# One tile's routed copy moved ahead of the absorption on ScalarE, and a Sinkhorn lead that differs by quarter

### What does this kernel compute?

```
# layer 0: x += ffn0(cond0(x))
h        = x @ W[condition]                        # per batch entry, over the 32 sequence places
xn       = h * rsqrt(mean(h*h))
H_res    = sinkhorn_log(xn @ W_res.T + base, 50 iterations, tau 0.1)   # 4 x 4 for each row
H_pre, H_post = softmax(xn @ W_pre.T + base), softmax(xn @ W_post.T + base)
H_res    = (1 - g) * I + g * H_res
y        = (sum_n h[n] * H_pre[n]) @ W_branch      # 4 streams of 128
x       += H_res @ h + outer(H_post, y)
# layer 1: x += ffn1(x @ w_eff.T)
u        = x @ w_eff.T                             # quantised weight plus LoRA
shared   = relu(u @ up_w)**2 @ down_w              # 512 -> 1024 -> 512
routed   = ((u @ fc1_w) @ expert_w * (sum of the two largest of u @ gate_w)) @ fc2_w
x       += layernorm(shared + routed) * gamma + beta
```

### Which lines change?

On ScalarE, `sink_absorb` moves from behind the routed copy of the group's tile 1 to behind that of tile 2, and the normalisation of each tile moves one tile on. The square sums of tile 1 and tile 5 now stand behind the normalisation of the tile before them. On VectorE the lead becomes 0, 2 and 3 units for quarters 0, 1 and 2 (the last entry is not used) in place of 3 everywhere; the units left over are worked between `add_routed` of tile 0 and the absorption, and the three units ahead of quarter 0 go away there. VectorE's four quarters are written out; its hardware loop over the first two goes. The other engines keep theirs.

```diff
-        ADV = 3
+        ADV = (0, 2, 3, 0)
...
-                        if j in (1, 2):
+                        if j == 1:
                             squares(q, t - 1)
-                            normalise(q, t - 1)
-                        if more and (g, j) == (0, 1):
-                            sink_absorb(q + 1)
+                        if j == 2:
+                            normalise(q, t - 2)
+                            if more and g == 0:
+                                sink_absorb(q + 1)
+                            squares(q, t - 1)
+                        if j == 3:
+                            normalise(q, t - 2)
...
-                early(ADV, GT)
-                routing(q, 0)
-                early(ADV + 1, GT + 1)
-                early(ADV + 2, GT + 2)
-                early(ADV + 3, GT + 3)
+                for t in range(GT):
+                    early(ADV[q] + t, GT + t)
+                    if t == 0:
+                        routing(q, 0)
                 add_routed(q, 0)
                 if more:
                     softmaxes(q + 1)
-                if more:
-                    units(q + 1, ADV + 4, ABSORB - ADV - 4)
+                    units(q + 1, ADV[q] + GT, ABSORB - ADV[q] - GT)
                     absorb(q + 1)
...
                 if prepares:
-                    units(q + 2, 0, 1)
-                    units(q + 2, 1, 1)
+                    units(q + 2, 0, 2)
                 add_routed(q, GT + 2)
                 if prepares:
-                    units(q + 2, 2, 1)
+                    units(q + 2, 2, ADV[q + 1] - 2)
                 add_routed(q, GT + 3)
...
-            units(1, 0, ADV)
-            with dve.Fori(0, NQ - 2) as q:
-                quarter(q, q % 2, True, True)
-            quarter(NQ - 2, (NQ - 2) % 2, True, False)
-            quarter(NQ - 1, (NQ - 1) % 2, False, False)
+            for q in range(NQ):
+                quarter(q, q % 2, q < NQ - 1, q < NQ - 2)
```

### Where does the old version spend its time?

How to read it: one execution, slowest core, us unless ns; L and a number is a source line. 1 busy time by engine, 2 the same in 40 slices (tenths; PEclk the granted TensorE clock), 3 DMA queues, 4 the chain that set the end, 5 groups by cost and what they waited for, 6 DMA issues and landing times.

```text
span 820.8 us, 12991 instructions
## 1 busy us (share of the span) xinstructions
PE 713.8 (87%) x2810; PEld 470.7 (57%) x2810; DVE 628.3 (77%) x3109; ACT 288.0 (35%) x571; POOL 375.8 (46%) x466
## 2 busy tenths in 40 slices
PE   5796989116895999999969999999799999999994
PEld 2773447105652676657645767566457656656751
DVE  7899999999999979687999697889996964800000
ACT  2161336113301453535214436252135225225421
POOL 3114347027203872249337731484368358434633
PEclk9997999656996999999989999999899999999998
DMA  8303015000003111011011110120001112000001
GB/s 240 119 2 102 0 47 185 0 0 2 0 2 97 46 34 32 2 39 65 0 64 65 39 39 0 39 65 1 13 2 51 40 38 65 1 13 14 27 13 38
DMA packets 20191, 33.71 MB, mean 41 GB/s; under 512 B 3976, under 2 KB 5128, under 8 KB 20128
## 3 DMA queue, kind: packets, MB, share of 16 engines
q1 hardware_dynamic: 20128, 33.06, 12.1%
HBM read 24.66 MB, written 8.39 MB: 40 GB/s over the span
## 4 chain that ended last, share of the span: by engine, by line
PE 47%; DVE 29%; issue 15%; POOL 4%; DVEq 2%; ACT 2%; DMA 0%; POOLq 0%; ACTq 0%
PE sb L526 20%; PE rb L526 11%; PE ub L526 9%; DVE x L1154 5%; PE tb L526 4%; DVE uv L1184 3%; DVE red L1183 3%; DVE uv L1179 3%; DVE red L1177 2%; DVE kt L1181 2%; DVE kt L1175 2%; PE ub L668 1%; DVEq L1191 1%; POOL z L425 1%; DVE lz L1127 1%
## 5 line engine op out<-in xcount | busy, mean ns | idle before, releaser
L526 PE MATMUL sb<-dn,rT 128*128 128x512 f32 x512 | 231.8, 597 | 4.5 <-DVE z L1260 4.5
L526 PEld LDWEIGHTS sb<-dn,rT 128*128 128x128 f32 x512 | 95.6, 191 | 102.1 <-issue 94.7
L1154 DVE SCALAR_TENSOR_TENSOR x<-h,coef,x 128x128 f32<-128x128 f32 x448 | 148.4, 383 | 0.7 <-issue 0.3
L361 POOL TENSOR_TENSOR held<-none 128x1 f32<-128x1 f32 x68 | 14.9, 219 | 269.5 <-ACT junk L884 189.4
L1260 DVE SCALAR_TENSOR_TENSOR z<-sb,rts 128x512 f32<-128x512 f32 x32 | 22.0, 686 | 99.5 <-issue 68.3
L1183 DVE TENSOR_REDUCE red<-kt 128x16 f32<-128x64 f32 (+1 forms) x356 | 82.2, 267 | 1.6 <-DVE red L1183 0.4
L439 POOL TENSOR_TENSOR x1T_lo<-hT,x1T_hi 128x512 fp32r<-128x512 f32 x32 | 46.7, 1460 | 77.6 <-ACT hT L764 77.6
L526 PE MATMUL ub<-x1T_hi,w_hi 128*128 128x512 f32 x256 | 72.9, 407 | 1.6 <-ACT rT L899 0.9
L1184 DVE RECIPROCAL uv<-red 128x16 f32<-128x16 f32 (+1 forms) x356 | 71.9, 239 | 1.2
L1179 DVE RECIPROCAL uv<-red 128x16 f32<-128x16 f32 (+1 forms) x356 | 72.0, 239 | 0.9 <-DVE red L1177 0.4
L526 PE MATMUL ub<-x1T_hi,w_lo 128*128 128x512 f32 x256 | 71.3, 401 | 0.0
(11 more groups left out here) (196 smaller groups left out, 1247.1 us busy)
## 6 DMA issues: line engine op xcount, KB each, us to landing
xin<-in_x_dram SPq DMA_DIRECT2D x32, 256.0 KB, 4.5
x<-in_x_dram SPq DMA_DIRECT2D x32, 256.0 KB, 2.7
out_dram<-x SPq DMA_DIRECT2D x32, 256.0 KB, 2.0
dn<-in_L_ffn_up_w_dram SPq DMA_DIRECT2D x1, 2048.0 KB, 9.6
dn<-in_L_ffn_down_w_dram SPq DMA_DIRECT2D x1, 2048.0 KB, 10.6
h<-in_L_cond_weight_dram SPq DMA_DIRECT2D x1, 1024.0 KB, 8.4
z<-in_L_ffn_fc_w_dram SPq DMA_DIRECT2D x2, 512.0 KB, 7.2
rT<-in_L_cond_weights_dram SPq DMA_DIRECT2D x4, 64.0 KB, 4.3
```

Of the source, the lines that this page charges most:

```text
L526: return nc.tensor.matmul(o, lhsT=l, rhs=r, start=start, stop=stop)
L1154: v.scalar_tensor_tensor(xs, src, c, xs, ALU.mult, ALU.add).then_inc(mix, 1)
```

### How fast was the old version?

| | |
|---|---|
| median of 3 runs | 824.74 us (823.85 to 824.79) |
| the profiled execution | 822.52 us |
| its span | 820.8 us, 12,991 instructions |
| PE busy | 713.8 us (87%) |
| DVE busy | 628.3 us (77%) |
| POOL busy | 375.8 us (46%) |
| ACT busy | 288.0 us (35%) |
| chain that ended last | PE 47%, DVE 29%, issue 15%, POOL 4% |

### What was predicted before the run?

The prediction took TensorE to bound the kernel from the first up product on. Its terms, 3 + 0.5 + 4 less about 0.7, summed to 6.8 us off, for 818.0 us, range 814.0 to 822.0.

### Faster or slower?

New time over old: 0.9884, so faster.

| | before | after |
|---|---|---|
| median | 824.76 us (823.85 to 828.05) | 814.97 us (812.80 to 817.36) |
| ratio | | 0.9884, 95% interval 0.9860 to 0.9908 |
| profiled execution, its span | 822.52, 820.8 us | 817.25, 815.5 us |
| instructions in the span | 12,991 | 11,733 |
| PE, DVE, POOL, ACT busy | 713.8, 628.3, 375.8, 288.0 us | 714.6, 621.9, 376.9, 287.1 us |

The account below looks back on a forecast made before the run.

Parts of the forecast that it names:

- The wait goes, but not all of it comes back: TensorE's 16.8 us wait for the routed copy in quarters 0 to 2 goes; add_routed of tile 1 becomes the limit.
- Quarter 0, about 3 us, less 0.7 for contention: Quarter 0: early add ends a 4.5 us wait, TensorE gains about 3 us; mixing contending with GpSimd costs about 0.7.
- Quarter 2, 3.5 to 4.5 us: Quarter 2: with the lead unchanged, TensorE gains 3.5 to 4.5 us.
- Quarter 1, 0 to 1 us: Quarter 1: add_routed of tile 1 comes 2.8 us later relative to TensorE, eating nearly all of 6.6; gain 0 to 1.
- GpSimd as the second limit: GpSimd's work behind tile 1's square sums ends 11 to 12 us after the add, holding back the next up product.
- The sum: Gains of quarters 0, 1 and 2: 3 + 0.5 + 4, less about 0.7 for contention, 6.8 us.
- The lead by quarter: VectorE: quarter 0's three units move behind the mixing, ending a 4.5 us wait; quarter 1's extra unit before the absorption costs 5.2.

### Why was the prediction right, and where its terms were off?

The main cause of the gain is the place of the absorption in ScalarE's program. ScalarE takes its instructions in order; the copy of the routed product of tile 2 stood behind a Ln and an Exp that wait for VectorE, and TensorE waited 5.68, 6.61 and 4.55 us for that copy in quarters 0, 1 and 2. With the absorption put behind the copy and nothing else changed, the kernel took 813.9 us against 823.7, and the quarters lost 10.2 us; with all of ScalarE's part it took 813.1 and they lost 11.4. With VectorE's part alone it took 823.8: nothing. The Trainium skill ("PSUM — Partial Sum Buffer", section "Engine vs sequencer instructions") says that ScalarE's queue is strictly first in, first out; the traces agree, the copy starting at 426.11 us, right behind the Exp of 425.89, though its input had been complete since 418.5.

Of the 9.66 us that the quarters lost, 3.2 are a stretch of products in quarters 0 and 1 that ran at TensorE's lower clock before the change and at the full clock after it; the forecast has no term for it. The other 6.5 alone would give some 818 us (an estimate, 824.8 less 6.5), inside the range too; that they come so near to the forecast's 6.8 is in part luck, as errors of quarters 0 and 1 nearly cancel.

Point by point:

- **The wait goes, but not all of it comes back.** Right. The three waits for the copy, 16.8 us, turned into waits for `add_routed` of tile 1, which the shared product of tile 3 needs: 15.46, 4.73 and 1.79 us after the change. The forecast named this limit and why (it comes behind the absorption and one more unit on VectorE).
- **The clock behind that wait.** The forecast put it at nothing. Behind the waits of 15.46 and 4.73 us TensorE's clock was at its lower level (granted clock 0.58 from 434.90 to 440.20). From its start to the next up product the shared product of tile 3 took 11.01 us in quarter 0 (271.04 to 282.05) and 10.98 in quarter 1 (434.93 to 445.91), where it had taken 8.69 in quarter 0 before (269.64 to 278.33): 2.3 us of each gain lost.
- **Quarter 0, about 3 us, less 0.7 for contention.** The number was met (2.24), its make-up not. `add_routed` of tile 1 hardly moved (74.75 us from the stage's start against 73.59), since the three units moved from ahead of the mixing to ahead of the absorption, and stayed ahead of this add. That is why this wait is the longest and why the early start of the mixing bought nothing. The mixing itself, now beside GpSimd, kept VectorE busy for 21.31 us where it had taken 18.86. The shared product of tile 3 then started 2.96 us earlier (75.44 against 78.40), as forecast; the clock behind the wait took 2.3 of that and left 0.6, and the later stretch at the full clock gave 1.6.
- **Quarter 2, 3.5 to 4.5 us.** Right: 4.39. The lead is 3 as before, and the wait left is 1.79 us, with the full clock behind it.
- **Quarter 1, 0 to 1 us.** This step failed; it gained 3.03. The limit was the one named, and two sizes were off. First, `add_routed` of tile 1 was to come 2.8 us later relative to TensorE (a unit of 5.2 more, the loop turn of 2.4 less), and it came 0.67 later. The loop turn gave 2.56 (45.50 to 42.94 us from the last add of quarter 0 to the first of quarter 1). But from the first add to the second it took 18.04 us in place of 14.81, 3.2 more and not 5.2. The two additions of the absorption had run beside GpSimd's work at 0.58 and 1.37 us; coming later they ran alone at 0.29 each, and from the start of the first to the Exp behind them 0.66 us went in place of 2.01, 1.35 less. The rest is in the units: the two ahead of the absorption took 10.33 us together where the one had taken 5.55. With the slack of about 4.4 us that `add_routed` had before, the shared product of tile 3 started 3.7 us earlier; 2.3 of these went to the lower clock behind the wait, and 1.45 were left when the next up product began. Second, the other 1.6 are the later stretch, and no part of the forecast.
- **The stretch at the full clock.** Before the change the up products right behind TensorE's transposes of the gates, some 34 us behind the wait for the copy, ran at a granted clock of 0.51 in quarter 1 (461.30 to 464.70) and 0.56 in quarter 0 (294.50 to 297.80); after it they ran at 1.00. With only the absorption's place changed they were at the lower clock still, and with all of ScalarE's part at the full one; with the quarters written out and the lead 3 besides, at the full one in quarter 0 and at the lower one in quarter 1. Why the clock fell there in some of these runs and not in others stays open.
- **GpSimd as the second limit.** The place was right, the weight small: in quarter 2 the first up product that reads the low parts waits 0.49 us for them, 12.5 us after the add (595.18 to 607.65); in quarters 0 and 1 it doesn't wait. The sum behind the branch product took 2.36 us and not about 1.87.
- **The sum.** Forecast 6.8, in the stages 9.7, by the ratio 9.6; the 815.0 us lie inside the range of 814.0 to 822.0, near its lower end. What the waits and the clock behind them gave is 6.5 (0.6, 1.5 and 4.4 for quarters 0, 1 and 2), near the forecast, but by errors that nearly cancel: quarter 0 gave 1.7 less than its 2.3, quarters 1 and 2 together 1.3 more than their 4.5. The 3.2 above it are the later stretch.
- **The lead by quarter.** The forecast put its cost in quarter 1 and a benefit in quarter 0. Its cost is real and its benefit is not: with ScalarE's order new, the quarters written out and the lead 3 throughout, the kernel took 811.0 us, and quarters 0 and 1 were 0.9 and 2.7 us shorter than after the whole change. Of VectorE's part only the writing out helps, 2.3 us in quarter 1. The loss stays hidden in the whole change since ScalarE's part pays for it. The order of these figures rests on the stages of one execution each.

### What carries over to other kernels?

Look on an in-order engine for a handshake with a slower engine that stands ahead of an evacuation the bottleneck needs; swap the two, and then ask what the bottleneck needs next, for the gain ends there. Work that is moved from in front of one hand-over to another place still in front of the next one frees nothing if the next one is the limit: three units moved in quarter 0 turned three short waits (3.4, 2.8 and 4.9 us with ScalarE's part alone) into one of 15.5 us. When stages repeat, compare them stage by stage; quarter 3, which the change doesn't touch, came out the same in both kernels (129.49 us). Then follow the lead of the bottleneck engine inside a stage and read its granted clock beside it: in quarters 0 and 1 a gain of 1.6 us each came some 27 us behind the wait, with no wait in it, from the clock alone.

### What did the runs show of the hardware?

- **The length of the preparation.** The untouched preparation ended at about 191 us in some executions and at 195.5 in others, and at 192.5 in one. The trace of after shows where: TensorE's granted clock, 1.00 in the stretch from 100 to 120 us before the change, was 0.83 there, and the first product of `w3` took 6.23 us where it had taken 3.68. The granted clock was 0.57 from 113.40 to 119.40 us, near its lower level (0.50, that is 1.2 GHz), in a stretch of full work. ScalarE's splits came late, and so did the Ln of the first absorption, which stands behind them (124.06 against 119.85 us). The windows view (stretch; length; busy us of PE, PEld, DVE, ACT, POOL; granted clock; DMA share; GB/s), before and then after:

```profile
100.00:120.00 20.00, 18.82 (x69) 10.11 (x68) 19.40 (x136) 8.14 (x17) 7.14 (x8) 1.00 0.02 4
```

```profile
100.00:120.00 20.00, 20.00 (x64) 11.13 (x63) 19.65 (x139) 5.16 (x12) 5.33 (x5) 0.83 0.00 1
```

  Of the four other runs two had the same 0.83 there, VectorE's part alone had 0.91 and ScalarE's part alone 1.00. One and the same kernel has executions some 4 us apart, so this need not go with the code; why the clock falls in one execution and not in another stays open.
- **The clock after a wait.** Two matmul instructions took 2.07 us right behind waits of 15.46, 4.92, 4.73, 4.06 and 3.05 us for the add of tile 1, and 1.12 or 1.13 behind waits of 2.72, 2.71, 1.80, 1.79, 1.71 and 1.39. Four of them took 1.98 us right behind waits of 1.61 and 2.82 us for the add of tile 0, and 3.44 and 3.78 behind waits of 2.87 and 4.49. Behind the waits of 15.46 and 4.73 us the lower clock cost 2.3 us more each until the next up product.
- **VectorE beside GpSimd.** The same 128x128 addition took 1.37 us before and 0.29 after. Before, it began with GpSimd's addition of `x` and `z` (424.45 us, 1.26 long) under way or just starting; after, GpSimd was done at 426.56 and idle. The Trainium skill ("SBUF — State Buffer", section "Who interferes with whom") says that a VectorE instruction with two SBUF inputs contends with a GpSimd instruction that reads SBUF, and calls the shared port pair an exclusive lock. The trace agrees: each of the two additions of before ended about 0.15 us behind the GpSimd instruction that was under way (424.46 and 424.30 us, 425.86 and 425.71). GpSimd's instructions then:

```profile
423.04 1.26 POOL L425 TENSOR_TENSOR z<-z,gammab 128x512 f32<-128x512 f32 x1
424.45 1.26 POOL L428 TENSOR_TENSOR x<-x,z 128x512 f32<-128x512 f32 x1
```
